# Gathered expert rows laid out as (head, quarter-tile token), dots split over VectorE and ScalarE

### What does this kernel compute?

```python
q = hidden_states @ Wq.T                      # 4 heads, 2 half keys each
sim = jnp.einsum('pbthn,hkpn->pbthk', q, keys)
sx, ix = jax.lax.top_k(sim[0], TOPK)          # TOPK = 8, 128 keys
sy, iy = jax.lax.top_k(sim[1], TOPK)
all_scores = (sx[..., :, None] + sy[..., None, :]).reshape(b, t, HEADS, TOPK * TOPK)
all_indices = (ix[..., :, None] * NUM_KEYS + iy[..., None, :]).reshape(b, t, HEADS, TOPK * TOPK)
scores, pk = jax.lax.top_k(all_scores, TOPK)
indices = jnp.take_along_axis(all_indices, pk, axis=-1)
down = down_embed[indices]                    # 4096 rows; a larger index reads the last one
up = up_embed[indices]
w = jnp.einsum('btd,bthkd->bthk', hidden_states, down)
w = jax.nn.silu(w) * jax.nn.softmax(scores, axis=-1)
experts_states = jnp.einsum('bthk,bthkd->btd', w, up)
mlp = jax.nn.silu(hidden_states @ Wg.T) * (hidden_states @ Wu.T) @ Wd.T
return mlp + experts_states
```

### Which lines change?

A gathered tile's slots are laid out anew. A transfer now fetches, on partition 32 i + t, the row of head i for token 32 j + t: one of four quarters j of the tile, and one rank g of the 8. The similarities of a gathered tile are computed in that layout by matmuls with 32 stationary columns, so indices and shares come out in it. Every row is fetched: indices past the last row are set to the last one, and the bounds check and the constant row are gone. The normalised tile h is stored to DRAM and read back four times, once for each head, with four quarters on each partition. VectorE multiplies the down halves of a group by it in place, in one instruction of 1024 columns; ScalarE sums each of the four, applies silu, and scales 32-column selection matrices (the shares set on repeated identities by VectorE); TensorE writes each quarter's products to its own 32 output partitions, one segment behind instead of two. The dense tiles' widened buffer is halved and filled in four steps instead of two.

```diff
-PACK_AT, SHARES_AT, FIRST_AT, WIDEN_AT, FINISH_AT = (2, 3), (2, 5), (2, 6), [(2, 7), (3, 5)], (7, 1)
+PACK_AT, SHARES_AT, FIRST_AT, WIDEN_AT, FINISH_AT = (2, 3), (2, 5), (2, 6), [(2, 7), (3, 3), (3, 5), (3, 6)], (7, 1)
...
+            def spread_h(n):
+                sp.wait_ge(h_ready, n.i + 1)
+                need(sp, rep_loaded[n.i % 2], 16 * HEADS * (n.i // 2))
+                sp.dma_start(h_rows[n.i % 2, :, :], h[:, :]).then_inc(h_stored, 16)
+                sp.wait_ge(h_stored, 16 * (n.i + 1))
+
+                need(sp, dots_ready, GROUPS * (n.i - 1))
+                for i in range(HEADS):
+                    sp.dma_start(h_rep[QUAD * i:QUAD * (i + 1), n.i % 2, :, :],
+                                 h_rows[n.i % 2, :, :].rearrange("(j t) d -> t j d", t=QUAD)).then_inc(rep_loaded[n.i % 2], 16)
...
                     for j in range(GS):
                         pool.indirect_dma_start(
                             rows[:, GS * (n % RING) + j, :], None, table,
-                            bass.IndirectOffsetOnAxis(ap=idx[:, c.i % 2, GS * g + j:GS * g + j + 1], axis=0),
-                            bounds_check=LAST - 1, oob_is_err=False).then_inc(gathered[n % RING], 16)
+                            bass.IndirectOffsetOnAxis(ap=idx[:, c.i % 2, TOPK * j + g:TOPK * j + g + 1], axis=0)).then_inc(gathered[n % RING], 16)
...
-                dve.scalar_tensor_tensor(out=idx[:, n.i % 2, :], in0=key_no[:, 0:SLOTS], scalar=float(NKEYS),
-                                         in1=key_no[:, SLOTS:2 * SLOTS], op0=ALU.mult,
-                                         op1=ALU.add).then_inc(idx_ready, 1)
+                ffn_chain.did(dve.scalar_tensor_tensor(out=flat_ix[:, :], in0=key_no[:, 0:SLOTS], scalar=float(NKEYS),
+                                                       in1=key_no[:, SLOTS:2 * SLOTS], op0=ALU.mult, op1=ALU.add))
+                ffn_chain.settle()
+                dve.tensor_scalar(idx[:, n.i % 2, :], flat_ix[:, :], float(LAST), None, ALU.min).then_inc(idx_ready, 1)
...
-                made = dve.tensor_tensor_reduce(products[:, s % GS, :], h[:, c.i % 2, :], rows[:, GS * (n % RING) + s % GS, 0:D],
-                                                1.0, 0.0, ALU.mult, ALU.add, dots[:, c.i % 2, 1 + s:2 + s])
...
+            def multiply(c, g):
+                n = GROUPS * c.i + g
+                down = rows[:, GS * (n % RING):GS * (n % RING + 1), 0:D]
+                dve.wait_ge(gathered[n % RING], 16 * GS * (n // RING + 1))
+                if g == 0:
+                    dve.wait_ge(rep_loaded[c.i % 2], 16 * HEADS * (c.i // 2 + 1))
+                dve.tensor_tensor(down, down, h_rep[:, c.i % 2, :, :], ALU.mult).then_inc(multiplied, 1)
+
+            def spread_shares(c, hf):
+
+
+                need(dve, weight_ready, GROUPS * c.i - GROUPS + 4 * hf + 4)
+                share = pv[:, c.i % 2, :].rearrange("p (j g) -> p g j", g=GROUPS)[:, 4 * hf:4 * (hf + 1), :]
+                dve.tensor_tensor(shares_on[:, hf, :, :].rearrange("p (g j) t -> p g j t", j=HEADS),
+                                  quad_ident[:, :].unsqueeze(1).unsqueeze(1).broadcast_to([P, 4, HEADS, QUAD]),
+                                  share.unsqueeze(3).broadcast_to([P, 4, HEADS, QUAD]), ALU.mult).then_inc(shares_ready, 1)
...
             def silu_dots(n):
                 c, g = G[n // GROUPS], n % GROUPS
-                a, b = (0 if g == 0 else 1 + GS * g), 1 + GS * (g + 1)
+                a, b = GS * g, GS * (g + 1)
+                act.wait_ge(multiplied, n + 1)
+                for j in range(GS):
+                    products = rows[:, GS * (n % RING) + j, 0:D]
+                    made = act.activation(products, products, ACT.Copy, accum_out=dots[:, c.i % 2, a + j:a + j + 1])
+                made.then_inc(dots_ready, 1)
                 act.wait_ge(dots_ready, n + 1)
                 act.activation(silu[:, c.i % 2, a:b], dots[:, c.i % 2, a:b], ACT.Silu).then_inc(silu_ready, 1)
...
-                for j in range(0 if g == 0 else 1, GS + 1):
-                    made = act.activation(diag[:, n % DIAGS, j - 1, :] if j else diag_last[:, :], ident, ACT.Copy,
-                                          scale=w[:, c.i % 2, GS * g + j:GS * g + j + 1])
-                made.then_inc(diag_ready, 1)
+                for j in range(GS):
+                    made = act.activation(weight[:, n % DIAGS, j, :], shares_on[:, g // 4, GS * (g % 4) + j, :], ACT.Copy,
+                                          scale=silu[:, c.i % 2, GS * g + j:GS * g + j + 1])
+                made.then_inc(weight_ready, 1)
...
+                    else:
+                        for j in (2 * f, 2 * f + 1):
+                            for kt in range(KT):
+                                for i in range(HEADS):
+                                    keys_of = wk_sb[:, kt, :].rearrange("p (a h n) -> p h a n", a=2, n=NKEYS)[:, i, :, :]
+                                    made = pe.matmul(ps_sim[f][QUAD * i:QUAD * (i + 1), 2 * NKEYS * (j % 2):2 * NKEYS * (j % 2 + 1)],
+                                                     ht_of(n)[:, kt, QUAD * j:QUAD * (j + 1)], keys_of,
+                                                     start=(kt == 0), stop=(kt == KT - 1))
...
-                for j in range(0 if g == 0 else 1, GS + 1):
-                    s = GS * g + j
-                    up = last_sb[:, D:2 * D] if s == 0 else rows[:, GS * (n % RING) + j - 1, D:2 * D]
-                    made = pe.matmul(ps_g[:, 0:D], diag[:, n % DIAGS, j - 1, :] if j else diag_last[:, :], up,
-                                     start=(s == 0), stop=(s == SLOTS))
+                for j in range(GS):
+                    made = pe.matmul(ps_g[QUAD * j:QUAD * (j + 1), 0:D], weight[:, n % DIAGS, j, :],
+                                     rows[:, GS * (n % RING) + j, D:2 * D], start=(g == 0), stop=(g == GROUPS - 1))
...
-                    if group > 1:
-                        experts(group - 2)
                     if seg == 0 and win > 0:
                         mlp_down(G[win - 1], 1)
+                    if group > 0:
+                        experts(group - 1)
```

More of the change, by code:

```diff
@@ L103, in gated_block @@
     QUAD = 32
-    HALF_T = QUAD // 2
+    PART_T = QUAD // 4
     assert GROUPS == 8 and SLOTS == QUAD and XS == QUAD
@@ L186, in gated_block @@
                     maxima[d] = len(maxima)
-            if seg == 2 and win > 0:
+            if seg == 1 and win > 0:
                 ends[G[win - 1]] = len(ends)
@@ L211, in gated_block @@
         wk_sb = sb("wk_sb", [P, KT, NH2 * NKEYS])
-        last_sb = sb("last_sb", [P, 2 * D])
         wg_sb = sb("wg_sb", [P, KT, INTER])
@@ L225, in gated_block @@
         x1_d = sb("x1_d", [P, 2, D])
-        h = sb("h", [P, 2, D])
+        h = sb("h", [P, D])
+        h_rep = sb("h_rep", [P, 2, HEADS, D])
         h_d = sb("h_d", [P, D])
@@ L230, in gated_block @@
         idx = sb("idx", [P, 2, SLOTS], I32)
[L231 to L234, removed]
+        pv = sb("pv", [P, 2, SLOTS])
+        dots = sb("dots", [P, 2, SLOTS])
+        silu = sb("silu", [P, 2, SLOTS])
+        quad_ident = sb("quad_ident", [P, QUAD])
+        shares_on = sb("shares_on", [P, 2, SLOTS // 2, QUAD])
+        weight = sb("weight", [P, DIAGS, GS, QUAD])
         o_sb = sb("o_sb", [P, 2, D])
@@ L240, in gated_block @@
         att_out = sb("att_out", [P, D])
-        products = sb("products", [P, GS, D])
         bn = sb("bn", [P, 3, 6])
@@ L259, in gated_block @@
         exp_inv = sb("exp_inv", [P, HEADS])
-        prob = sb("prob", [P, SLOTS])
+        flat_ix = sb("flat_ix", [P, SLOTS])
         clamped = sb("clamped", [P, SLOTS])
@@ L264, in gated_block @@
         rows = sb("rows", [P, RING * GS, 2 * D])
-        diag = sb("diag", [P, DIAGS, GS, P])
-        diag_last = sb("diag_last", [P, P])
         down_t = sb("down_t", [P, KT, EXPERTS])
@@ L275, in gated_block @@
         first_hot = sb("first_hot", [P, QUAD, XS])
-        first_wide = sb("first_wide", [P, HALF_T, P])
+        first_wide = sb("first_wide", [P, PART_T, P])
         second_hot = sb("second_hot", [P, 2, 4, NKEYS])
@@ L296, in gated_block @@
         keys_loaded = sem("keys_loaded")
-        last_loaded = sem("last_loaded")
         mlp_loaded = sem("mlp_loaded")
@@ L336, in gated_block @@
         gathered = [sem(f"gathered{g}") for g in range(RING)]
+        multiplied = sem("multiplied")
         dots_ready = sem("dots_ready")
         silu_ready = sem("silu_ready")
-        w_ready = sem("w_ready")
-        diag_ready = sem("diag_ready")
-        rows_cleared = sem("rows_cleared")
+        shares_ready = sem("shares_ready")
+        weight_ready = sem("weight_ready")
+        h_stored = sem("h_stored")
+        rep_loaded = [sem("rep_loaded0"), sem("rep_loaded1")]
         rows_used = sem("rows_used")
@@ L354, in gated_block @@
         d_finished = sem("d_finished")
+        h_rows = nc.dram_tensor("h_rows", [2, P, D], F32, kind="Internal").ap()
         block = stack.enter_context(nc.Block())
```

(108 more changed lines are left out.)

### What does the profiler show before the change?

One profiled execution on the slowest core, in us unless ns is written; L12 is line 12 of the kernel. 1 busy time (PEld: TensorE's weight loads), 2 busy tenths in 40 slices (PEclk: granted clock), 3 DMA queues, 4 the chain that ended last, 5 costly groups with the idle time before them and its releaser, 6 DMA issues. The chain is left out here.

```text
span 1322.3 us, 22839 instructions
## 1 busy us (share of the span) xinstructions
PE 1146.8 (87%) x6360; PEld 972.2 (74%) x6360; DVE 1009.8 (76%) x5131; ACT 563.2 (43%) x1505; POOL 920.4 (70%) x876
## 2 busy tenths in 40 slices
PE   5487788899888889988788998879889997988998
PEld 3376577788767778877678787768778885877887
DVE  5877887778778877878877886887787688777653
ACT  1243354444335364433445443344643434454343
POOL 3777566677766776776677677667767766676774
PEclk9698999999999999999999999999999989999999
DMA  4333222233422222432222232321223232112332
GB/s 163 109 91 94 61 80 59 53 96 93 112 57 57 51 60 72 116 87 77 57 57 53 74 109 77 86 68 48 60 71 110 80 84 65 43 43 55 79 97 68
DMA packets 109727, 101.52 MB, mean 77 GB/s; under 512 B 47596, under 2 KB 84588, under 8 KB 109152
## 3 DMA queue, kind: packets, MB, share of 16 engines
q0 software_dynamic: 69120, 57.72, 17.7%
q1 hardware_dynamic: 40048, 42.21, 10.1%
q10 hardware_dynamic: 432, 0.14, 0.0%
HBM read 264.64 MB, written 4.19 MB: 203 GB/s over the span
## 5 line engine op out<-in xcount | busy, mean ns | idle before, releaser
L454 POOL DMA_INDIRECT rows<-in_table,idx x864 | 907.7, 1051 | 389.4 <-issue 265.0
L1068 PE MATMUL ps_g<-rows,diag 128*128 128x256 f32 x1728 | 426.1, 391 | 55.5 <-ACT diag L885 55.5
L885 ACT ACTIVATE diag<-consts_sb,w 128x128 f32<-128x128 f32 x864 | 275.3, 389 | 410.3 <-DVE w L712 410.2
L1068 PEld LDWEIGHTS ps_g<-rows,diag 128*128 128x128 f32 x1728 | 326.6, 195 | 124.4 <-ACT diag L885 70.4
L702 DVE CUSTOM_DVE_ANT_0 products<-h,rows 128x256 f32<-128x256 f32 x864 | 347.2, 418 | 23.2 <-DMA rows<-in_table,idx 17.5
L1032 PE MATMUL ps_sim<-wk_sb,ht_g 128*128 128x512 f32 x216 | 104.4, 628 | 23.9 <-ACT ht_g L866 12.1
L1044 PE MATMUL ps_u<-ht_g,wu_sb 128*128 128x128 f32 x864 | 110.9, 284 | 15.2 <-DVE mlp_m L720 15.2
L1044 PEld LDWEIGHTS ps_u<-ht_g,wu_sb 128*128 128x128 f32 x864 | 105.5, 199 | 16.2 <-DVE mlp_m L720 16.2
L1044 PE MATMUL ps_a<-ht_g,wg_sb 128*128 128x128 f32 x864 | 106.4, 276 | 0.0
L1044 PEld LDWEIGHTS ps_a<-ht_g,wg_sb 128*128 128x128 f32 x864 | 103.8, 192 | 2.0
L1054 PE MATMUL ps_g<-wd_sb,mlp_m 128*128 128x256 f32 x432 | 102.9, 381 | 0.0
(11 more groups left out here) (139 smaller groups left out, 1392.8 us busy)
## 6 DMA issues: line engine op xcount, KB each, us to landing
up_sb<-in_table SPq DMA_DIRECT2D x48, 512.0 KB
rows<-in_table,idx POOLq DMA_INDIRECT x864
x_sb<-in_x SPq DMA_DIRECT2D x32, 128.0 KB, 2.2
ctx_sb<-in_ctx SPq DMA_DIRECT2D x32, 128.0 KB, 2.6
out_y<-o_sb SPq DMA_DIRECT2D x32, 128.0 KB
wg_sb<-in_wg_t SPq DMA_DIRECT2D x1, 1024.0 KB, 7.9
wu_sb<-in_wu_t SPq DMA_DIRECT2D x1, 1024.0 KB, 9.9
wd_sb<-in_wd_t SPq DMA_DIRECT2D x1, 1024.0 KB, 11.9
```

The costliest lines, as they stand in the source:

```text
L454: pool.indirect_dma_start(rows[:, GS * (n % RING) + j, :], None, table, bass.IndirectOffsetOnAxis(ap=idx[:, c.i % 2, GS * g + j:GS * g + j ...
L885: made = act.activation(diag[:, n % DIAGS, j - 1, :] if j else diag_last[:, :], ident, ACT.Copy, scale=w[:, c.i % 2, GS * g + j:GS * g + j ...
L1068: made = pe.matmul(ps_g[:, 0:D], diag[:, n % DIAGS, j - 1, :] if j else diag_last[:, :], up, start=(s == 0), stop=(s == SLOTS))
```

### How long did it take before?

| | |
|---|---|
| time, median of 3 (lowest to highest) | 1325.23 us (1323.22 to 1325.54) |
| the profiled execution's own time, and its span | 1324.13 us, 1322.3 us |
| PE busy | 1146.8 us (87%) |
| PE weight loads busy | 972.2 us (74%) |
| DVE busy | 1009.8 us (76%) |
| ACT busy | 563.2 us (43%) |
| POOL busy | 920.4 us (70%) |
| moved by DMA | 101.52 MB |

### Faster or slower?

Run time went up by 11.0%.

The changed kernel takes 1471.37 us (median of 8, 1470.74 to 1472.01) against 1325.28 us (median of 8): ratio 1.1104, 95% interval 1.1092 to 1.1116. It is 11% slower. The forecast was 1246 us.

The account below looks back on a forecast made before the run. GpSimd's gathers plus their waits were taken to set the end, with TensorE, 87% busy, the other bound. From 1322.3 us, less 103.7 of waiting for TensorE, plus 25 for stalls and 2 for the timed run: 1246 us, range 1205 to 1360.

Parts of the forecast that it names:

- the sum: Whole kernel: 1322.3 - 103.7 + 25 = 1244 us, and 2 for the timed run, giving 1246 us.
- the gathers as the pace: GpSimd: 864 indirect transfers with their issue take 1172.7 us, 1.357 us each, setting the pace wherever rings are full.
- late slots and ScalarE's queue: Allowance of 25 us in the sum, kept for stalls from late ring slots and from ScalarE's queue.
- The wait to be removed: GpSimd's 103.7 us of waiting for TensorE's expert matmuls to free a ring slot, expected to leave the path.
- Narrow matmuls side by side: TensorE's expert products: four 32-column products side by side in the array, most of 426.1 us expected to overlap.
- 64 narrow similarity instructions: TensorE, gathered tiles' similarities: 8 wide instructions become 64 narrow ones, about even if four overlap.
- narrow matmuls would run one after another: TensorE: serial narrow matmuls would cost more, near 1470 us; held less likely, with no chance of its own given.
- VectorE's and ScalarE's work: VectorE: one multiplication a group, perhaps 1.1 us, 240 us in all; ScalarE about 920 us busy, under the gathers' pace.
- the terms given: ScalarE per group: four 256-column sums and four 32-column weights, some 3.2 us against 1.5 before.
- Traffic: DMA: 226 MB gathered instead of 57.72; gather queue 17.7% becomes 69%, all about 84% of span; fits, narrowly.
- The strongest way to slower: Gathers: the repeated last row or the load lifts a transfer to 1.5 us, giving 1365 us; slower overall 0.25.

### Why was the prediction wrong?

**Main cause.** The change brings TensorE's expert products from two segments behind the gathered group to one, while ScalarE's part of a group grows from a silu and four diagonals to four sums (1.6 us on the chain), a silu (0.2) and four weights (1.0). ScalarE does these last in its segment, after what it takes from TensorE and, in a third of the waits, after standing for VectorE's multiplication; TensorE waits for them near the start of its next segment. Before, it scaled a group's diagonals at the head of the next segment, and TensorE used them a segment after that. So now the engines take turns: TensorE stands 354.2 us for weights, before 55.5 for diagonals, and the chain that ended last is 48% TensorE, 26% ScalarE and 16% VectorE, though none is over 71% busy. With the products alone taken two segments behind again (and a tile's finish one segment later with them) the kernel took 1361.6 us instead of 1471.4, and that wait fell to 29.2 us.

**Its amplifier.** After such gaps TensorE is granted the lower of its two clocks (1.2 instead of 2.4 GHz) for a while: sixteen matmuls behind a gap of 3.50 us took 3.19 us where they took 2.03 without one, at a grant of 0.50 for part of them, and the mean grant fell from 0.97 to 0.85. TensorE is in the loop, so its turns get longer. With the gaps filled by 980 extra matmuls the grant was 0.946 and the time 1403.5 us, 68 us less. No run had both this and the second segment, so the 68 and the 110 us are not to be added. The Trainium skill, "TensorE: Matmul & The Clock Gate", Part 1, says of the clock that "the default state is throttled, and activity releases the throttle"; the traces agree in that 244.2 us more of matmuls raised the grant from 0.85 to 0.946.

**The step that failed** is the sum. It took the gathers as the pace (1.357 us each), took off the 103.7 us for which they waited on TensorE, and put everything that late slots and ScalarE's queue could cost at 25 us. Only busy times and one wait were counted. The edit's "one segment behind instead of two" was described ahead of the forecast and never priced: ScalarE's group was compared with the gathers' pace (3.2 us in a segment), when what mattered was that its 2.8 us or more, counted from TensorE's last result, lie between two instructions of TensorE. The wait to be removed did not leave: GpSimd still stood 101.2 us for TensorE, and, the start left out, 118.5 us (before 20.7) for indices that VectorE brought late; with the products two segments behind, the latter was 24.2 us. Only with the order loosened, the dots fused on VectorE again and the last row not fetched did the wait for TensorE shrink to 28.8 us, and that kernel took 1259.6 us, close to the 1246 forecast. So the sum describes a kernel without the lock-step and without the traffic; the changed kernel had both.

**Narrow matmuls side by side: right.** Eight instructions of a group take 0.64 us where they took 1.89, and the busy time of all groups' products fell from 426.1 to 157.0 us, a factor of 2.7, at a lower mean clock. The Trainium skill, "TensorEngine Tiling (Array Packing)", Theoretical Speedup, gives up to 4 times for 32 columns; the trace agrees within that bound. The 64 narrow similarity instructions of a tile were about even with the 8 wide ones, as forecast (105.2 us in all, before 104.4). The prediction also named, as less likely, that narrow matmuls would run one after another and cost near 1470 us. That is the measured time by luck: the mechanism did not occur.

**VectorE's and ScalarE's work: right.** One multiplication of a group takes 1.218 us (1.1 forecast); ScalarE's busy time is 868.4 us (920 forecast; the terms given, 1.7 us more in each of 216 groups, make 930). Size of work was not the fault.

**Traffic: right that it fits, wrong that it is then free.** The forecast put the DMA engines' load at 84% of the span, "narrowly" fitting. That share was taken of the 1322 us before; in the forecast time of 1246 us the same load is near 89%. The gather queue alone then needed 1000 us of packet time instead of 912, and its 68% came out right by luck, through the longer span; in the loosened kernel with fused dots it was 74.5%. The strongest way to slower, that every row fetched would lift a gather to 1.5 us, did not happen: GpSimd took 1.377 us a gather with its issue (before 1.357), and with the check put back alone the kernel took 1475.3 us. But with the order loosened and the dots fused on VectorE the full fetch costs 95 us (1355.0 against 1259.6 us), by rows that land late (118.4 against 39.4 us of VectorE's waiting), by table blocks that TensorE waits for (56.0 us, then none), and by the store of h, 7% of the chain. So undoing the lock-step does not by itself make the change pay: three quarters of the gathered bytes are the same last row, and the time to be won, 66 us under the kernel before, needs them not to be moved. Whether that can be had with the last row's share kept was not tried.

What stays open: whether ScalarE taking the sums ahead of the scores, at a distance of one segment, would do as well as the second segment. It was not tried; in one stretch a group's products lay ready for 5 us before ScalarE reached them, but in a third of TensorE's waits ScalarE was itself waiting for VectorE, where the order would not help. How much of the gain in the 1259.6 us is the narrow products' and how much is the work that was left out was not isolated either.

### What carries over to other kernels?

In a fixed order over several engines, price the distance between producer and consumer first: an edit that brings a consumer one stage nearer can cost more than the work it removes, and it shows in no busy time, only in a chain that hops between half-idle engines. Write down, for the tightest pair, what the producer's queue still holds when the consumer reaches its wait. And expect a second limit (here traffic) that shows no cost in ablation as long as the first one holds; test it again once the first is undone.

### What did the runs show of the hardware?

- Extra work on TensorE made a kernel faster: 244.2 us of filler matmuls, 68 us less time, through the granted clock (0.85 to 0.946).
- An indirect transfer's issue on GpSimd is shorter without a bounds check: the median is 946 ns in the changed kernel, 998 ns before and 1002 ns with the check put back. Over the 864 it is 47 us (942.9 against 990.1 us busy), too little to be seen as long as the order binds.
- A gather's issue gets longer beside VectorE's multiplication of 1024 columns by two SBUF operands: in the changed kernel the 287 gathers that overlap one take 1.35 us in the mean, the other 577 take 0.97 (in part because a long one overlaps more easily). With four fused dots of 256 columns in its place the mean of all is 0.985 us, against 1.091.
- An accumulated sum on ScalarE is two instructions: the pass of 256 columns (404 ns) and an accumulator read (189 ns); on the chain a sum takes 0.4 us, since the read overlaps the next sum's pass (starts 0.40 us apart).
